# Split-product order and waits of the query, key and up projections in a fused embedding, attention and feed-forward kernel

## What was changed

The query and key products are now issued for two outputs at a time, each in its own bank. First come all products that use the high part of the columns, the key output before the query output, with a wait on ScalarE's counter for each half; then the products with the low part, with a wait on VectorE's counter for each half. The up projection takes the high part of both halves and then the low part of both, with a wait for each half in m = 0. `three` has its last two products in the other order, for all callers. The two "xt" entries of DENSE trade places, so the first half of the columns goes to the bank that "ss" had and the second to the bank that "dn" 0 had.

```diff
--- before.py
+++ after.py
@@ -59,7 +59,7 @@
 DENSE = [("o", 0), ("o", 1), ("pix", 0), ("pix", 1), ("pix", 2), ("v", 0), ("pix", 3), ("pix", 4),
          ("pix", 5), ("emb", 0), ("x2t", 0), ("x2t", 1), ("up", 0), ("up", 1), ("up", 2), ("up", 3), ("up", 4),
          ("up", 5), ("up", 6), ("up", 7), ("mt", 0), ("emb", 1), ("ht", 0), ("ht", 1), ("v", 1), ("dn", 0),
-         ("dn", 1), ("ss", 0), ("xt", 0), ("spare", 0), ("xt", 1), ("qk", 0), ("qk", 1), ("qk", 2), ("qk", 3), ("mt", 1)]
+         ("dn", 1), ("ss", 0), ("xt", 1), ("spare", 0), ("xt", 0), ("qk", 0), ("qk", 1), ("qk", 2), ("qk", 3), ("mt", 1)]
 PER = {"pix": 6, "emb": 2, "up": 8, "o": 2, "ht": 2, "xt": 2, "qk": 4, "v": 2, "ss": 1,
        "dn": 2, "x2t": 2, "mt": 2}
 LAG = {"pix": 0, "emb": 0, "ht": 0, "xt": 0, "qk": 0, "v": 1, "o": 3, "x2t": 3, "up": 3,
@@ -326,8 +326,8 @@
             def three(ps, stat, mov, start, stop):
 
                 mm(ps, stat[0], mov[0], start=start, stop=False)
-                mm(ps, stat[0], mov[1], start=False, stop=False)
-                return mm(ps, stat[1], mov[0], start=False, stop=stop)
+                mm(ps, stat[1], mov[0], start=False, stop=False)
+                return mm(ps, stat[0], mov[1], start=False, stop=stop)
 
 
             eng.wait_ge(p["w"], 7)
@@ -383,16 +383,24 @@
                 last.then_inc(pe[name], 1)
 
             def queries_keys(pair, k):
-                eng.wait_ge(*emptied(pair, "qk", k))
-                ps = bank_of("qk", k)
-                if isinstance(pair, int) and pair == 0 and k == 0:
+
+                ps = [bank_of("qk", k + j)[:, 0:T2] for j in range(2)]
+                w_ = [[[z[:, j, c, (k // 2) * 128:(k // 2) * 128 + 128] for z in wa] for c in range(2)] for j in range(2)]
+                if pair == 0 and k == 0:
                     eng.wait_ge(v["wa"], 1)
-                if k == 0:
-                    eng.wait_ge(v["xt"], count(2, pair, 2))
-                for c in range(2):
-                    last = three(ps[:, 0:T2], [w[:, k % 2, c, (k // 2) * 128:(k // 2) * 128 + 128] for w in wa],
-                                 [q[:, c] for q in aT], c == 0, c == 1)
-                last.then_inc(pe["qk"], 1)
+                for j in (1, 0):
+                    eng.wait_ge(*emptied(pair, "qk", k + j))
+                    for c in range(2):
+                        if k == 0 and j == 1:
+                            eng.wait_ge(a["xt"], count(2, pair, c + 1))
+                        mm(ps[j], w_[j][c][0], aT[0][:, c], start=(c == 0), stop=False)
+                        mm(ps[j], w_[j][c][1], aT[0][:, c], start=False, stop=False)
+                for j in range(2):
+                    for c in range(2):
+                        if k == 0 and j == 0:
+                            eng.wait_ge(v["xt"], count(2, pair, c + 1))
+                        last = mm(ps[j], w_[j][c][0], aT[1][:, c], start=False, stop=(c == 1))
+                    last.then_inc(pe["qk"], 1)
 
             def values(pair, k):
 
@@ -424,10 +432,10 @@
                 ps = bank_of("up", m)
                 if isinstance(pair, int) and pair == 0 and m == 0:
                     eng.wait_ge(v["tern"], 3)
-                if m == 0:
-                    eng.wait_ge(v["x2t"], count(2, pair, 2))
-                for c in range(2):
-                    for i in range(2):
+                for i in range(2):
+                    for c in range(2):
+                        if m == 0:
+                            eng.wait_ge((v if i else a)["x2t"], count(2, pair, c + 1))
                         last = mm(ps[:, 0:T2], wup[:, c, m * 128:m * 128 + 128], xT2[i][:, c],
                                   start=(c == 0 and i == 0), stop=(c == 1 and i == 1))
                 last.then_inc(pe["up"], 1)
@@ -581,11 +589,9 @@
                         down(t - 3, 1, 2)
                     if A and k == 7:
                         queries_keys(t, 0)
-                        queries_keys(t, 1)
                     scores_columns(t, u, k)
                     if A and k == 7:
                         queries_keys(t, 2)
-                        queries_keys(t, 3)
                     pair, gi = (t - 2, k + 2) if k < 6 else (t - 1, k - 6)
                     if live(pair):
                         weighted_values(pair, u if k < 6 else 1 - u, gi)
```

## What the kernel has to compute

```
h = patches(x) @ W_embed + b_embed + pos_embed        # 64 x 196 x 256
h = concatenate([h, txt], axis=1)                     # 64 x 228 x 256
a = layernorm(h)
q, k, v = a @ Wq.T, a @ Wk.T, a @ Wv.T                # 16 heads of 16
probs = softmax(causal(q @ k.T / sqrt(16)))
h = h + (probs @ v) @ Wo.T + bo
z = layernorm(h); z = z / (rms(z) + 1e-8)
g = gelu(z @ ternary(w_up).T)                         # 1024 wide
g = g / (rms(g) + 1e-8)
out = h + g @ ternary(w_down).T
```

## Baseline

| what | value |
|---|---|
| median of three runs | 2037.98 us |
| the profiled execution | 2038.7 us, span 2037.0 us |
| TensorE matmul busy | 1927.0 us (95%) |
| VectorE, ScalarE, GpSimd busy | 1467.2 us (72%), 1312.1 us (64%), 893.7 us (44%) |
| chain that ended last | TensorE 89%, VectorE 5%, ScalarE 2% |
| aT_lo on that chain | 2% |
| granted TensorE clock, mean | 0.981 of full speed |
| TensorE idle until xT_lo (before the up products) | 1.4 us, once |

### Its profile

How to read it: one execution, slowest core, us unless ns; L and a number is a source line. 1 busy time by engine, 2 the same in 40 slices (tenths; PEclk the granted TensorE clock), 3 DMA queues, 4 the chain that set the end, 5 groups by cost and what they waited for, 6 DMA issues and landing times.

```text
span 2037.0 us, 59822 instructions
## 1 busy us (share of the span) xinstructions
PE 1927.0 (95%) x25090; PEld 1570.8 (77%) x25090; DVE 1467.2 (72%) x2717; ACT 1312.1 (64%) x1986; POOL 893.7 (44%) x1067
## 2 busy tenths in 40 slices
PE   4789999999999999999999999999999999999875
PEld 3668878778878877777877877887787788788654
DVE  3667778777777777777777777787777777777753
ACT  3447666666776666766666677666677666767652
POOL 1124444544444444444454444444444445444443
PEclk8889999999999999999999999999999999999987
DMA  5011111111111101111111111110111111010000
GB/s 147 15 45 40 55 50 51 44 35 45 50 50 55 50 28 51 40 54 50 52 44 33 45 50 50 55 50 29 50 42 53 50 54 50 25 50 21 30 29 23
DMA packets 66117, 93.72 MB, mean 46 GB/s; under 512 B 10083, under 2 KB 59719, under 8 KB 65593
## 3 DMA queue, kind: packets, MB, share of 16 engines
q1 hardware_dynamic: 65848, 89.90, 15.6%
HBM read 45.03 MB, written 14.94 MB: 29 GB/s over the span
## 4 chain that ended last, share of the span: by engine, by line
PE 89%; DVE 5%; ACT 2%; issue 2%; POOL 1%; DMA 1%; SPq 0%; ACTq 0%; DVEq 0%; POOLq 0%
PE dense L324 50%; PE score L324 21%; PE pvps L324 9%; PE dense L342 4%; PE dense L381 2%; DVE aT_lo L896 2%; PE dense L544 2%; PE dense L370 1%; POOL acc L1168 1%; ACT aT_hi L655 1%; DVE mx L946 1%; DMA borow<-bo 1%; ACT pr L668 0%; DVE mx L945 0%; DVE st L930 0%
## 5 line engine op out<-in xcount | busy, mean ns | idle before, releaser
L1149 POOL TENSOR_SCALAR_AFFINE_SELECT pr<-pr 114x456 f32<-114x456 f32 x512 | 311.7, 633 | 868.2 <-ACT pr L668 868.1
L668 ACT ACTIVATE pr<-score 114x1368 f32<-114x1368 f32 x256 | 335.7, 1311 | 296.5 <-PE score L324 296.1
L945 DVE TENSOR_REDUCE mx<-score 114x4 f32<-114x456 f32 x256 | 161.4, 630 | 261.9 <-PE score L324 261.5
L946 DVE TENSOR_REDUCE mx<-score 114x4 f32<-114x912 f32 x256 | 281.4, 1099 | 0.0
L324 PE MATMUL dense<-wdn,g 128*114 128x256 bf16 x1024 | 241.7, 281 | 2.0 <-ACT g L677 1.2
L324 PE MATMUL score<-qm,km 32*114 32x228 f32 (+1 forms) x4096 | 221.3, 330 | 18.8 <-DVE mx L946 15.6
L324 PE MATMUL dense<-wdn,gl 128*114 128x256 bf16 x1024 | 234.8, 275 | 0.0
L1168 POOL TENSOR_TENSOR acc<-acc,sq 128x456 f32<-128x456 f32 x192 | 222.5, 1159 | 18.9 <-POOL acc L1168 0.4
L324 PEld LDWEIGHTS score<-qm,km 32*114 32x114 f32 x4096 | 175.6, 174 | 69.5 <-issue 40.3
L324 PE MATMUL score<-km,qm 32*114 32x114 f32 (+1 forms) x4096 | 222.1, 331 | 7.4 <-ACT pr L668 6.7
L324 PE MATMUL pvps<-pr,vp 114*32 114x228 f32 (+1 forms) x4096 | 205.2, 318 | 0.7 <-POOL pr L1149 0.4
(11 more groups left out here) (125 smaller groups left out, 4432.2 us busy)
## 6 DMA issues: line engine op xcount, KB each, us to landing
pix<-x SPq DMA_DIRECT2D x64, 588.0 KB
rs<-raw SPq DMA_DIRECT2D x256, 57.0 KB, 2.0
cx<-raw SPq DMA_DIRECT2D x256, 57.0 KB, 2.0
out<-h SPq DMA_DIRECT2D x64, 228.0 KB
h<-txt SPq DMA_DIRECT2D x32, 64.0 KB, 7.2
km<-wqkvo SPq DMA_DIRECT2D x1, 1024.0 KB, 13.6
h<-w_upT SPq DMA_DIRECT2D x1, 1024.0 KB, 13.9
km<-w_embed SPq DMA_DIRECT2D x1, 768.0 KB, 6.6
```

What stands on the lines that cost most here:

```text
L668: act(pr[q % 2][:], score[0:R, :, 0:SW], ACT.Exp, scale=float(HD) ** -0.5).then_inc(a["exp"], 1)
L945: nc.vector.tensor_reduce(mx[:, m, 0, x:128:32], score[0:R, :, 0:R], AX.X, ALU.max)
L946: nc.vector.tensor_reduce(mx[:, m, 1, x:128:32], score[0:R, :, R:SW], AX.X, ALU.max).then_inc(v["max"], 1)
L1149: nc.gpsimd.affine_select(out=blocks, in_=blocks, compare_op=ALU.is_ge, fill=0.0, base=0, pattern=[[0, 4], [1, R]], channel_multiplier=-1) ...
```

## Timing with the edit

New time over old: 0.9886, so faster.

The changed kernel takes 2015.99 us (median of 4 runs, 2009.92 to 2019.44) against 2038.76 us for the kernel before, timed beside it (4 runs). The ratio is 0.9886, with a 95% interval of 0.987 to 0.9901: 22.8 us or 1.1% faster. The forecast was 2021 us, between 2013 and 2032.

What follows compares the result with a forecast made beforehand. The prediction took TensorE, busy 95% of the span, to bound the steady loop. Its terms, -18.4 + 3 - 1.5 = about -17 us, gave 2021 us, 8 times in 10 between 2013 and 2032.

Steps and rivals of the forecast that it cites:

- regular wait for both low halves: Before the query and key products: TensorE's 30 waits, 18.4 us in all, 0.61 us a step, would close whole.
- all eight products with high halves: First two query and key outputs: eight of twelve products start from high halves alone, occupying TensorE until about 1054.4.
- the work of the other engines: Later in the step: VectorE's and ScalarE's work follows from TensorE's outputs and moves forward too; no size given.
- The give-back: Fourth query/key output: waits for the bank of the later first query output, at most about 0.1 us a step, 3 us.
- the only listed stall: Up products: they stalled once for 1.4 us, so their new order gains 1 to 3 us, 1.5 in the sum.
- the exchange of banks: The exchanged banks: worth nothing the prediction could see.
- The order in `three`: Products reordered inside `three`: worth nothing the prediction could see.
- The feared end: Late first query output and more waits hold TensorE 0.7 us in 30 steps: 21 us against 18 gained, 2041 us.

## Looking back

### Why the prediction was right, and where its terms were off

**The main cause.** The prediction said that TensorE's regular wait for both low halves (the parts that VectorE writes) before the query and key products would close, because eight products use the high halves alone. The gap did close, and that is the main cause of the 22.8 us. TensorE idled there 18.4 us in 30 waits before and not at all after. The stretch that holds the gap fell from 1.681 to 1.025 us a step, 19 us in 29 steps. With the old wait put back in front of the new order of products, 15.6 us of waiting and a time of 2035.1 us came back (ratio to the kernel before 0.998, against 0.9886 for the changed kernel). With the query and key products as before and only the rest of the change kept, the kernel took 2029.37 us (ratio 0.9953) and its list had the wait again, 18.3 us. The Trainium skill, "Perfetto Trace Analysis", section "Optimization Strategy", says to look for the gaps of the limiting engine, to find the semaphore that it waits for, and to make the dependency start sooner or complete faster. The gap was found in this way here, 0.58 us in one step with the low halves as what released it. It was closed by another way than those two: the low halves come no sooner after their transposes (1.72 us behind the start of the last one in both kernels), and other products fill the time.

**Why the key output comes first.** The prediction counted all eight products with high halves as free to start. Four of them are not. Those of the query output write the bank from which VectorE takes the second low half, so by the program they wait for the same counter of both low halves as the old code did. Only the four of the key output, whose bank is free, can run before. They were enough: TensorE came to the query output 0.43 us after VectorE was done (1043.12 against 1042.69 in one step; 0.43 us in all but the first three). With the query output first, the products would by the same counters start behind the low halves again; no run tests this.

**Nothing else took over.** The prediction held that the work of the other engines would move forward with TensorE. It did: VectorE was busy 72% and ScalarE 64% of the span before, and of the 47 stretches of a step only the one before the second pair of query and key outputs grew by more than 0.02 us.

**The give-back.** The prediction said that the first query output, complete after ten products instead of six, would make the fourth output wait for its bank, at most 0.1 us a step, 3 us. The mechanism was right and the size a bit small: the stretch before it grew from 0.784 to 0.926 us, 0.14 us a step or 4.1 us. With the second query output ahead of the second key output, the bank of the former being free, the stretch was 0.783 us, and the kernel took 2006.76 us (ratio 0.9841).

**The up projection.** The prediction took the only listed stall, 1.4 us once, and gave the new order 1 to 3 us. The step that failed here is to take a wait that no list shows for no wait. The low halves ended 0.15 us before the first up product in all steps but the one with the stall, and TensorE could have gone on 0.17 us sooner. With the old order of the up products put back alone the stretch went from 0.723 to 0.894 us and the kernel took 2021.02 us (ratio 0.991, interval 0.9896 to 0.9925, which overlaps that of the changed kernel, so the stretch is the proof). The term is 0.17 x 29 = 5 us.

**The banks.** The prediction gave the exchange of banks nothing. In the steps it is worth 0.09 to 0.10 us, 2.7 to 2.9 us in all: the first half of the columns no longer needs the bank that VectorE is still reading for the down result. With the old places put back alone the transposes started 0.15 us behind the end of that reading in every step, and a step took 59.25 us against 59.15. The timing of that kernel (ratio 0.9875, interval 0.9859 to 0.989) doesn't resolve it.

**The sum.** 19.0 for the gap, 5.0 for the up products and 2.7 for the banks, less 4.1 given back, is 22.6 us; measured 22.8. The forecast of 17 us was short by 5.8 us: 3.5 of them are the up products (5.0 against 1.5) and 2.7 the banks (against nothing); the gap itself gave 0.6 more (19.0 against 18.4), and the give-back took 1.1 more (4.1 against 3). The order in `three` shows no effect, though no run changes it alone: the stretches of the value, embedding and output projections, which use it, are the same within 0.015 us.

**The feared end.** The strongest way to a slower kernel was a hold-up of 0.7 us a step at the fourth output. It was 0.14 us, since ScalarE was idle when the first query output was done and its two copies (1.18 us together) were nearly covered by the rest of the products and the column scores.

### What to carry to other kernels

When an operand comes in two parts from two engines in turn, issue everything that needs the early part first, across several accumulation banks, and wait for each part where it is first used. Begin with an output whose bank is free of the engine that is awaited. Then look at which bank the later result holds: an output that completes later frees its bank later, and the next user of that bank should be the last in line. A wait that no list names can still cost (0.17 us a step here): compare the distance from the releasing instruction's end to the waiting one's start, and the length of the same stretch in the two kernels.

### What the runs showed of the hardware

**Two lengths of one wake-up.** With the same pair of low halves awaited, the first product started 0.15 us after VectorE's end in the kernel before and 0.06 us after it where further, already satisfied waits stood between that wait and the product (the stretch is 1.681 and 1.587 us). The traces show what differs. In each step one semaphore instruction (EVENT_SEMAPHORE) stands ahead of the first weight load. In the kernel before it is the one that waits for the low halves:

```profile
L391 PEldq EVENT_SEMAPHORE  x1: 51/51/51, 1053.0 to 1053.0; - x1
```

```profile
1053.09 0.19 PEld L324 LDWEIGHTS dense<-aT_hi,wa_hi 128*128 128x128 f32 x1 [0.66 <-DVE aT_lo L896]
```

It starts 0.04 us after VectorE's end (1052.97; the row rounds its start of 1053.01), takes 0.05 us, and the weight load follows 0.12 us after VectorE's end. With the further waits behind, the semaphore instruction carries one of those and has run long before the low halves are ready (VectorE ends at 1049.38):

```profile
L397 PEldq EVENT_SEMAPHORE  x1: 51/51/51, 1048.2 to 1048.2; - x1
```

```profile
1049.43 0.19 PEld L324 LDWEIGHTS dense<-aT_hi,wa_hi 128*128 128x128 f32 x1 [0.59 <-DVE aT_lo L904]
```

Here the weight load itself waits, and it starts 0.05 us after VectorE's end. The up products of the kernel before have the same form with the same lengths (0.04, 0.05 and 0.15 us), and so has the kernel with only the query and key products put back. So in these traces a wait that ends late costs 0.09 us more where the semaphore instruction carries it. The Trainium skill, "Perfetto Trace Analysis", section "Identifying Dependency Chains", notes that an instruction with waits on several engines may have extra semaphore instructions ahead of it. The traces agree with the extra instruction, and show one also where both waits are for VectorE (the query and key products of the kernel before).

**Where the spread of the runs comes from.** Between 300 and 1900 us TensorE's granted clock is 1.00 of full speed, the upper of its two levels (2.4 GHz), in both kernels. In the first 150 us and in the last 80 to 110 us TensorE is often idle, and the mean clock there is a mixture of the two levels that differs by run. Stretches of the kernel before and of the changed one (us, TensorE busy, granted clock, DMA share, GB/s):

```profile
60.00:150.00 90.00, 70.12 (x925) 0.84 0.09 26
150.00:160.00 10.00, 10.00 (x111) 0.92 0.01 2
...
1990.00:2030.00 40.00, 22.51 (x127) 0.73 0.04 12
```

```profile
60.00:150.00 90.00, 71.42 (x920) 0.81 0.09 26
150.00:160.00 10.00, 9.93 (x96) 0.87 0.00 1
...
1970.00:2010.00 40.00, 23.82 (x135) 0.78 0.05 14
```

The four runs of the changed kernel order themselves by the mean clock of the whole run: 2009.92 us at 0.983, 2012.86 at 0.981, 2019.13 and 2019.44 at 0.978. So 9.5 us of spread, a third of which is more than some of the effects sought here, goes with the mean clock, and where a trace was kept the clock is below 1.00 only at the start and the end of the launch. An undisturbed step repeats within 0.02 us, and effects of a few us were read from the steps for that reason. The profiled execution of the changed kernel is one of its two longer ones (2019.13 us). Outside the 29 steps it took 3.1 us more than the profiled execution of the kernel before, which is why the two profiled spans differ by 19.6 us and the medians by 22.8.
